# Turning every second chunk of a recurrent mixer by DMA as 16-bit halves, in place of TensorE

**Trace summary.** How to read it: one execution, slowest core, us unless ns; L and a number is a source line. 1 busy time by engine, 2 the same in 40 slices (tenths; PEclk the granted TensorE clock), 3 DMA queues, 4 the chain that set the end, 5 groups by cost and what they waited for, 6 DMA issues and landing times.

```text
span 872.9 us, 14563 instructions
## 1 busy us (share of the span) xinstructions
PE 850.0 (97%) x4125; PEld 426.3 (49%) x4189; DVE 784.4 (90%) x1255; ACT 701.1 (80%) x1239; POOL 714.9 (82%) x780
## 2 busy tenths in 40 slices
PE   3899999999999999999999999999999999999998
PEld 3445445445445454454454444544544545445444
DVE  7999999999999999999999999999999999999863
ACT  6788888888888888888888888888888888888862
POOL 2679888888888888888888888888888888888775
PEclk9999999999999999999999999999999999999999
DMA  9233333333333333333333333333333333331221
GB/s 321 54 85 103 108 97 99 108 102 96 102 102 99 103 98 109 102 93 105 102 96 102 102 106 99 96 108 102 95 103 102 97 106 97 108 91 57 70 61 61
DMA packets 108799, 88.38 MB, mean 101 GB/s; under 512 B 73820, under 2 KB 74088, under 8 KB 108776
## 3 DMA queue, kind: packets, MB, share of 16 engines
q1 hardware_dynamic: 108776, 88.12, 34.5%
HBM read 37.75 MB, written 33.55 MB: 82 GB/s over the span
## 4 chain that ended last, share of the span: by engine, by line
PE 95%; DVE 2%; DMA 1%; issue 1%; SPq 0%; ACT 0%; DVEq 0%
PE R_ps L374 13%; PE R_ps L375 13%; PE R_ps L373 13%; PE VO_ps L374 13%; PE VO_ps L373 13%; PE VO_ps L375 13%; PE F_ps L387 12%; PE XT L308 6%; DMA gate<-in_L_attn_Wr_dram 1%; PE Y_ps L313 0%; DVE rinv L638 0%; SPq L231 0%; DVE state L653 0%; DVE wr_lo L627 0%; DVE wvo_lo L627 0%
## 5 line engine op out<-in xcount | busy, mean ns | idle before, releaser
L870 POOL TENSOR_TENSOR gate<-gate 128x512 f32<-128x512 f32 x127 | 161.4, 1271 | 95.0 <-ACT gate L499 93.8
L373 PE MATMUL R_ps<-wr_hi,r_hi 128*128 128x512 f16 x512 | 194.0, 379 | 0.0
L374 PE MATMUL R_ps<-wr_lo,r_hi 128*128 128x512 f16 x512 | 194.0, 379 | 0.0
L375 PE MATMUL R_ps<-wr_hi,r_lo 128*128 128x512 f16 x512 | 194.0, 379 | 0.0
L373 PE MATMUL VO_ps<-wvo_hi,v_hi 128*128 128x512 f16 x512 | 193.6, 378 | 0.0
L374 PE MATMUL VO_ps<-wvo_lo,v_hi 128*128 128x512 f16 x512 | 193.6, 378 | 0.0
L375 PE MATMUL VO_ps<-wvo_hi,v_lo 128*128 128x512 f16 x512 | 193.6, 378 | 0.0
L653 DVE TENSOR_TENSOR_SCAN state<-decay,state,XT 128x512 f32<-128x512 f32 x128 | 163.7, 1279 | 19.0 <-ACT W L459 7.4
L874 POOL TENSOR_TENSOR gate<-gate 128x512 f32<-128x512 f32 x127 | 162.3, 1278 | 18.2
L454 ACT ACTIVATE W<-XT,amix 128x512 f32<-128x512 f32 x128 | 84.7, 662 | 104.9 <-PE XT L308 103.3
L879 POOL TENSOR_TENSOR x_sb<-x_sb,gate 128x512 f32<-128x512 f32 x127 | 161.8, 1274 | 0.3
(11 more groups left out here) (121 smaller groups left out, 1205.0 us busy)
## 6 DMA issues: line engine op xcount, KB each, us to landing
x_sb<-in_L_attn_x_dram SPq DMA_DIRECT2D x128, 256.0 KB, 2.7
out_dram<-x_sb SPq DMA_DIRECT2D x127, 256.0 KB, 2.1
yT<-y SPq DMA_TRANSPOSE x128, 2.4
gate<-in_L_attn_Wo_dram SPq DMA_DIRECT2D x1, 1024.0 KB, 7.3
wv_in<-in_L_attn_Wv_dram SPq DMA_DIRECT2D x1, 1024.0 KB, 9.8
gate<-in_L_attn_Wr_dram SPq DMA_DIRECT2D x1, 1024.0 KB, 12.0
rhs_in<-in_L_ffn_rhs_dram SPq DMA_DIRECT2D x1, 1024.0 KB, 12.0
out_dram<-x_sb SPq DMA_DIRECT2D x2, 128.0 KB, 1.9
```

The source lines that it names most:

```text
L373: pe.matmul(bank[:, out], hi[:, g, c, cols], w_hi[:, c, out], start=(c == 0), stop=False)
L374: pe.matmul(bank[:, out], hi[:, g, c, cols], w_lo[:, c, out], start=False, stop=False)
L375: last = pe.matmul(bank[:, out], lo[:, g, c, cols], w_hi[:, c, out], start=False, stop=(c == HC - 1))
L870: pool.tensor_tensor(sf[:, r % 2, :], sf[:, r % 2, :], f1[:, r % 2, :], ALU.mult).then_inc(silu_done, 1)
```

**Timings so far.**

| what | value |
|---|---|
| time, median of 3 | 874.97 us |
| the profiled execution's own time | 874.67 us |
| its span | 872.9 us |
| TensorE busy | 850.0 us, 97% |
| VectorE busy | 784.4 us, 90% |
| GpSimd busy | 714.9 us, 82% |
| ScalarE busy | 701.1 us, 80% |
| DMA, share of 16 engines | 34.5% |
| the DMA transpose of y, median from issue to landing | 2.4 us |
| mean granted TensorE clock | 0.998 of 2.4 GHz |

**Task.**

```python
def _L0_attn_ref(x, time_decay, time_mix_k, time_mix_v, time_mix_r, Wk, Wv, Wr, Wo):
    d = jnp.exp(-jnp.exp(time_decay))
    def step(state, xt):
        new_state = xt + state * d
        return (new_state, state)
    _, prev = lax.scan(step, init, jnp.swapaxes(x, 0, 1))
    prev = jnp.swapaxes(prev, 0, 1)
    v_in = x * time_mix_v + prev * (1.0 - time_mix_v)
    r_in = x * time_mix_r + prev * (1.0 - time_mix_r)
    v = jnp.einsum('bsh,oh->bso', v_in, Wv)
    r = jax.nn.sigmoid(jnp.einsum('bsh,oh->bso', r_in, Wr))
    return r * jnp.einsum('bsh,oh->bso', v, Wo)

xn = _layernorm(x, axis=-1)
s = _L0_attn_ref(xn, ...)
g = _silu(_L0_ffn_ref(xn, rhs))   # rows of xn and columns of rhs to int8 by their largest magnitude
x = x + s * g
```

**Patch.** The odd chunks (1 and 3) of each group, from chunk 7 on, are no longer transposed on TensorE. ACT copies features 128 to 255 and 384 to 511 of each normalised tile, seen as 16-bit integers, into `halves`, with the lower and upper halves of each fp32 apart. SyncE stores 128 KB of it for each tile to a scratch in DRAM, and one slot later issues a DMA transpose from there into `xT` in SBUF, viewed as 16-bit words. For these chunks ACT and the scan read `xT`, and the scan reads its decay from a copy in PSUM. The even chunks stay on TensorE. On ACT, `normalise` now comes ahead of `receptance` in the slot.

```diff
@@ -53,6 +53,8 @@
 
     x_rows = x.rearrange("b s h -> (b s) h")
     out_rows = out.rearrange("b s h -> (b s) h")
+
+    split_rows = nc.dram_tensor("split_rows", [2 * GT, 2 * P, 2 * P], I16, kind="Internal").ap()
 
     with ExitStack() as ctx:
         def sb(name, shape, dt=F32):
@@ -86,6 +88,8 @@
         r_hi = sb("r_hi", [P, 2, HC, GTOK], F16)
         r_lo = sb("r_lo", [P, 2, HC, GTOK], F16)
         qT = sb("qT", [P, GT, HC * P], BF16)
+        halves = sb("halves", [P, GT, 2, 2, P], I16)
+        xT = sb("xT", [P, 2, 2, GTOK])
         gate = sb("gate", [P, 8, H])
         f1 = gate[:, 0:2, :]
         sf = gate[:, 2:4, :]
@@ -140,6 +144,7 @@
         W_ps = [psum("W0"), psum("W1")]
         tr_ps, tv_ps = W_ps
         last_banks = [VO_ps, XT_ps[1]]
+        decay_ps = XT_ps[1][:, 0:HC]
         v32_ps = Y_ps
         wo_banks = [Y_ps, R_ps, VO_ps, F_ps]
         wr_banks = [R_ps, F_ps, R_ps, F_ps]
@@ -169,6 +174,10 @@
         y_done, q_done = sem("y_done"), sem("q_done")
         yT_done = [sem("yT_even"), sem("yT_odd")]
         xT_done, tmix_done, scan_done = sem("xT_done"), sem("tmix_done"), sem("scan_done")
+        split_done = sem("split_done")
+        split_stored = [sem(f"split_stored{j}") for j in range(GT)]
+        xT_turned = [sem("xT_turned_even"), sem("xT_turned_odd")]
+        decay_copied = sem("decay_copied")
         state_zero = sem("state_zero")
         v32_done, r32_done = sem("v32_done"), sem("r32_done")
         v_hi_done, r_hi_done, v_lo_done, r_lo_done = sem("v_hi_done"), sem("r_hi_done"), sem("v_lo_done"), sem("r_lo_done")
@@ -219,6 +228,16 @@
 
             return (u + ahead) // 2 if isinstance(u, int) else (u - r) // 2 + (r + ahead) // 2
 
+        def by_dma(u, r, ahead):
+
+            return (r + ahead) % 2 == 1 and not (isinstance(u, int) and u + ahead < GT + 2)
+
+        def turned(u, r):
+
+            if by_dma(u, r, 5):
+                return xT[:, ((r + 5) // GT) % 2, (r + 5) % GT // 2, :]
+            return XT_ps[(r + 5) % 2][:, :]
+
         def wait(eng, semaphore, value):
 
             if not isinstance(value, int) or value > 0:
@@ -237,6 +256,21 @@
                 wait(sp, y_done, u + 5)
                 wait(sp, q_done, u + 3)
                 sp.dma_start_transpose(yT[:, r % 2, :, :], y[:, r % 2, :]).then_inc(yT_done[r % 2], 16)
+
+            def store_halves(t):
+                sp.wait_ge(split_done, t - GT + 1)
+                if t >= 3 * GT:
+                    sp.wait_ge(xT_turned[t // GT % 2], 64 * ((t // GT - 1) // 2))
+                sp.dma_start(split_rows[t % (2 * GT), :, :].rearrange("(p h) f -> p h f", h=2),
+                             halves[:, t % GT, :, :, :].rearrange("p h k f -> p h (k f)")).then_inc(split_stored[t % GT], 16)
+
+            def turn_halves(t):
+                g = t // GT
+                sp.wait_ge(split_stored[t % GT], 16 * g)
+                if g > 2:
+                    sp.wait_ge(scan_done, (g - 1) * GT)
+                cols = slice(t % GT * 2 * P, (t % GT + 1) * 2 * P)
+                sp.dma_start_transpose(xT[:, g % 2, :, :].bitcast(I16)[:, :, cols], split_rows[t % (2 * GT), :, :]).then_inc(xT_turned[g % 2], 16)
 
             def fill():
                 for t in range(2):
@@ -259,12 +293,18 @@
                     turn_rows(*of(t, 4))
 
             def slot(u, r):
+                for t in range(GT, GT + 3) if u == 0 else range(GT + 3, GT + 6) if u == 1 else range(u + 8, u + 9):
+                    if u >= 0 and t < NT:
+                        turn_halves(t)
                 if live(u, 15):
                     ring = (r + 15) % RING
 
                     turns = (u + 15) // RING if isinstance(u, int) else (u - r) // RING + (r + 15) // RING
                     wait(sp, out_stored[ring], turns * 16)
                     sp.dma_start(x_sb[:, ring, :], x_rows[bass.ds((u + 15) * P, P), :]).then_inc(x_loaded[ring], 16)
+                for t in range(GT, GT + 3) if u == -1 else range(GT + 3, GT + 6) if u == 0 else range(u + 9, u + 10):
+                    if t < NT:
+                        store_halves(t)
                 if live(u, 4):
                     turn_rows(u, r)
                 if ending(u):
@@ -411,7 +451,7 @@
                         fp32_product(VO_ps, v_hi, v_lo, wvo_hi, wvo_lo, g, j, v_hi_done, v_lo_done, group_end).then_inc(VO_done, 1)
                 if live(u, 1) and not closing(u):
                     int8_product(u, r)
-                if live(u, 6):
+                if live(u, 6) and not by_dma(u, r, 6):
                     turn_chunk(u, r)
 
             fill()
@@ -449,14 +489,21 @@
 
             def mix_x_r(u, r):
                 c, p = (r + 5) % GT, (r + 5) % 2
-                wait(act, xT_done, u + 6)
+                if by_dma(u, r, 5):
+                    turns = groups(u, r, 5)
+                    odd = ((r + 5) // GT) % 2
+                    wait(act, xT_turned[odd], (turns - odd) * 32 + 64 * odd)
+                elif isinstance(u, int) and u < 2:
+                    wait(act, xT_done, u + 6)
+                else:
+                    wait(act, xT_done, pairs(u, r, 5) + 4)
                 wait(act, r32_done, u + 5)
-                act.activation(tr_ps[:, :], XT_ps[p][:, :], ACT.Copy, scale=amix[:, 1, c:c + 1])
+                act.activation(tr_ps[:, :], turned(u, r), ACT.Copy, scale=amix[:, 1, c:c + 1])
 
             def mix_x_v(u, r):
                 c, p = (r + 5) % GT, (r + 5) % 2
                 wait(act, v32_done, u + 5)
-                act.activation(tv_ps[:, :], XT_ps[p][:, :], ACT.Copy, scale=amix[:, 0, c:c + 1]).then_inc(tmix_done, 1)
+                act.activation(tv_ps[:, :], turned(u, r), ACT.Copy, scale=amix[:, 0, c:c + 1]).then_inc(tmix_done, 1)
 
             def upper_r(u, r):
                 c, g, p = (r + 5) % GT, ((r + 5) // GT) % 2, (r + 5) % 2
@@ -492,6 +539,21 @@
                     wait(act, amax_done, u + 7)
                     act.activation(lscale[:, gs, ja - 1:ja + 1], amax[:, ga, ja - 1:ja + 1], ACT.Copy,
                                    scale=1.0 / INT8_MAX).then_inc(lscale_done, 1)
+
+            def split(u, r, ahead):
+                t = (r + ahead) % GT
+                g = ((r + ahead) // GT) % 2
+                wait(act, xn_done, u + ahead + 1)
+                wait(act, split_stored[t], groups(u, r, ahead) * 16 - 16)
+                bits = xn[:, g * GT + t, 0:H].bitcast(I16).rearrange("p (k o f h) -> p o h k f", o=2, f=P, h=2)
+                act.copy(halves[:, t, :, :, :], bits[:, 1, :, :, :]).then_inc(split_done, 1)
+
+            def split_slot(u, r):
+                if isinstance(u, int) and u < 1:
+                    for t in range(3):
+                        split(*of(GT + 3 * (u + 1) + t, 9), 9)
+                elif live(u, 9):
+                    split(u, r, 9)
 
             def sigmoid_f(u, r):
                 wait(act, f1_done, u + 1)
@@ -512,13 +574,14 @@
                     sigmoid_f(u + 1, r + 1)
                 if live(u, 2):
                     integers(u, r)
+                if live(u, 9):
+                    normalise(u, r)
                 if live(u, 1):
                     receptance(u, r)
-                if live(u, 9):
-                    normalise(u, r)
                 if live(u, 5):
                     upper_r(u, r)
                     upper_v(u, r)
+                split_slot(u, r)
                 if live(u, 6):
                     row_scales(u, r)
                 if live(u, 4):
@@ -650,7 +713,10 @@
                 c, p = (r + 5) % GT, (r + 5) % 2
                 k = (r + 5) // GT % GS * GTOK
                 wait(dve, tmix_done, u + 6)
-                dve.tensor_tensor_scan(state[:, c, k + 1:k + GTOK + 1], decay[:, c:c + 1].to_broadcast([P, GTOK]), XT_ps[p][:, :],
+                if isinstance(u, int) and by_dma(u, r, 5):
+                    dve.wait_ge(decay_copied, 1)
+                rate = decay_ps if by_dma(u, r, 5) else decay
+                dve.tensor_tensor_scan(state[:, c, k + 1:k + GTOK + 1], rate[:, c:c + 1].to_broadcast([P, GTOK]), turned(u, r),
                                        state[:, c, k:k + 1], ALU.mult, ALU.add).then_inc(scan_done, 1)
 
             def mix_r_in(u, r):
@@ -749,6 +815,9 @@
                     mix_v_in(u, r)
                 if live(u, 11):
                     row_moments(u, r)
+                if isinstance(u, int) and u == 0:
+                    dve.wait_ge(scan_done, 6)
+                    dve.tensor_copy(decay_ps, decay[:, :]).then_inc(decay_copied, 1)
                 if live(u, 6):
                     row_maximum(u, r)
                 if live(u, 5):
```

**Effect.** The edit saved 2.8% of the run time.

The changed kernel takes 850.37 us (median of 4 runs, 849.81 to 851.09) against 874.21 us of the kernel before on the same chip (4 runs, 873.43 to 876.47). The medians are 23.8 us, or 2.7%, apart; the ratio of the two sets of runs is 0.9719 with a 95% interval of 0.9703 to 0.9735.

What follows compares the result with a forecast made beforehand. TensorE, busy 97% of the span, was taken to bound the steady part. From 875 us, less 27 for transposes, plus 2 for waits within slots and 2 on the way in, came 852 us, range 845 to 873.

Steps and rivals of the forecast that it cites:

- The bound, and the price of a turned chunk: TensorE, steady slots: turning one chunk holds it 0.44 us; removed from 61 slots, that saves 27 us.
- ACT's added work fits: ACT, each slot: occupied 5.33 us, plus a copy of about 0.61 us, comes to 5.9, under the 6.26 us slot.
- How near the next bound is: ACT and DVE, each slot: at 5.9 and 6.1 us or less, both stay under 6.26 by only 0.2 to 0.4 us.
- 2 us for waits of the engines on each other in the slots: Within slots: DVE waiting on ACT's v_hi and ACT on TensorE were given 2 us in total.
- 2 us on the way in: First two slots: ACT makes six copies instead of two, adding up to 2 us.
- The way to the other side: DRAM transposes land late or SyncE falls behind: 0.6 us lost in 61 slots, 885 us; chance of slower 0.17.

**Why the prediction was right.**

The forecast was 852 us with a range of 845 to 873; measured are 850.37 us. Main cause: TensorE bounds the kernel, and the change takes 0.44 us of transposes from it in 61 of its slots. With only those transposes left out of the kernel before, and nothing added, it takes 848.56 us against 875.53 us; with everything that the change adds, but the transposes still on TensorE, it takes 876.46 us against the same 875.53 us. The gain is TensorE's time, and the added work is all but free.

- **The bound, and the price of a turned chunk.** The forecast read 0.44 us from the start of the transposes to the start of the next product, and multiplied by 61 to 27 us. The trace after has slots of 6.48 and 6.04 us by turns, and from chunk 24 to 122, 49 pairs of slots, the scans gain 21.4 us, 0.44 us in each pair. The end of the busy record (0.60 us for the four transposes) would have given 37 us; the distance between starts is the right measure, as matmuls overlap.
- **ACT's added work fits.** Forecast: 5.33 us occupied in a slot (its own figures, 6.48 - 1.13, give 5.35), plus 0.61 us of a copy, about 5.9 us, under 6.26 us. Measured: busy 376.77 of 400 us, 0.942 of a slot of 6.26 us, 5.90 us, and the copy takes 0.624 us. The Trainium skill, page "ScalarE: Activation LUTs", section "What ACT_TABLE_LOAD costs", gives 186 ns and 0.833 ns an element for an ACTIVATE with immediate scale and bias, and says that two back to back overlap by about 93 ns. For 512 elements that comes to an estimate of 0.61 us, and the trace agrees: 0.62 us for the copy, which reads every other 16-bit word, and 0.52 us to the next start.
- **How near the next bound is.** Forecast: room of 0.2 to 0.4 us a slot. With the copy made twice ACT is busy 399.74 of 400 us, the slot is 6.32 us and the kernel takes 859.8 us. A copy adds 0.52 us, so without the second one ACT would fill 5.80 us, and the room was 0.46 us. The 5.80 us still hold a wait of 0.1 us for DVE, so ACT's own work is nearer 5.7 us (an estimate).
- **2 us for waits of the engines on each other in the slots.** This is the term that was mis-sized: it measured nothing. From chunk 24 to 122 the slots are TensorE's 6.48 and 6.04 us, 6.26 on average, and as long as in the kernel with only the transposes left out, though DVE and ACT are busy 382.3 and 376.8 of 400 us. Waits between the others (from 200 to 600 us, 11.5 us of DVE on ACT and 21.4 us of ACT on TensorE) were all within their room. That also holds with the old order on ACT (851.42 us, a ratio of 0.9723 against the change's 0.9719), so the new order was not needed either. In the traces the last scan comes 25.2 us earlier, where the forecast's terms add up to 23 us, and this term is nearly all of that difference. The medians are 23.8 us apart and the forecast of 852 us was 1.6 us high; 0.8 us of it is where it started from, 875 us in place of 874.21, and differences of 1 us are within what the runs scatter (849.81 to 851.09 us).
- **2 us on the way in.** Forecast for six copies in two slots. The trace has 2.06 us: the last scan is 25.18 us ahead of the kernel before, against 27.24 us where only the transposes are left out. The amount was right, in part by luck, as its cause is the copies only in part; there are three. The new order on ACT puts the scans of chunks 5 and 6 back by 0.57 us (measured in the kernel before with this order alone). The copies put them back by 0.81 us each (with the old order and all copies the scans are 0.81 and 1.62 us behind, with the new order and the six copies cut to two elements each 0.57 and 0.58). And SyncE's issues hold chunk 7: ACT waits 1.1 us for the DMA transpose of tile 7, in front of which three DMA transposes, a load, three stores, the DMA transpose of y and a store of 256 KB are issued with hardly a gap. With the copies cut that wait is 1.8 us, and only 0.6 us of the 2.06 came back; with the old order 0.24 us did. The 1.2 us left go with SyncE by the trace, but no run shows that.
- **The way to the other side,** late DMA transposes, 0.6 us in each of 61 slots. It happened once, at the first such chunk. Of the 61 chunks that come by DMA, ACT waited for one, as the view of tile `xT` in the changed kernel says:

```profile
engine op xcount: duration ns min/median/max, first and last start us, forms
L273 SPq DMA_TRANSPOSE xT<-split_rows x124: 1193/1225/2097, 52.8 to 797.0; - x124
...
  DMA xT<-split_rows: 1.1, 1
...
DMA to landing us min/median/max: 2.5/2.7/4.5
```

The one waited for landed 4.5 us after its issue, the median 2.7 us. SyncE issues a DMA transpose in 1.2 us and two a slot fit in 6.26 us; from 207 to 617 us it waits 147.6 us, 100.1 of them for the copies, which is idle time of an engine with room. That the fp32 chunk travels as 16-bit halves costs the ACT copy. The Trainium skill, page "DMA: Bandwidth & Descriptors", section "DMA Transpose (X-bar)", lists 2-byte types only for this transpose, on its ucode path; here it turned 16-bit integers, and no run tried another width.

**What to carry to other kernels.**

Where one engine bounds every slot, price what leaves it by the distance between the starts of its neighbours, not by its busy record, and ask of each engine that takes the work over whether its whole slot stays under the new, shorter one. Here ACT, busy 94% of the slot, and DVE, busy 96%, cost nothing in the steady slots. What the change costs is paid in the pipeline's first slots, where the new copies, stores and transposes come in a bunch and the first turned chunk is wanted soon.

**What was unexpected of the hardware.**

- More traffic, 120.65 MB in place of 88.12, lengthened no steady slot. The DMA queue's share rose from 34.5% to 50.8%; the loads of 256 KB still land 2.7 us after issue, the transposes of y 2.4 us, and the stores 2.3 us in place of 2.1. The transposes from DRAM (2.7 us) are hardly later than those from SBUF.
- An engine's busy time can hold short waits, as the record of an instruction that waits for 0.1 us still overlaps the one before it. ACT's 5.90 us a slot in the changed kernel were 5.80 us, a second copy taken off, when it had no idle time, and 0.1 us of these is still a wait for DVE. And with nothing changed but the order of two of ACT's instructions in the kernel before, ACT's busy time is 707.1 us in place of 701.1, with the same 1239 instructions; v_hi then follows r_hi after 0.62 us in place of 0.51.
- The scan with its data in SBUF and its decay in PSUM takes 1.267 us, against 1.280 us the other way round, but ACT's mix from SBUF takes 0.679 us in place of 0.662 us.
